# Smaller bucket units, 16-bit places and other route one-hots in a graph layer's edge counting

**Trace summary.** How to read it: one execution, slowest core, us unless ns; L and a number is a source line. 1 busy time by engine, 2 the same in 40 slices (tenths; PEclk the granted TensorE clock), 3 DMA queues, 4 the chain that set the end, 5 groups by cost and what they waited for, 6 DMA issues and landing times.

```text
span 435.1 us, 7346 instructions
## 1 busy us (share of the span) xinstructions
PE 407.6 (94%) x2498; PEld 347.1 (80%) x2498; DVE 334.8 (77%) x871; ACT 180.3 (41%) x315; POOL 109.4 (25%) x96
## 2 busy tenths in 40 slices
PE   2589999999999998997999999999999999999997
PEld 1377777797888787876888777999999888888664
DVE  7889999979658799585877998356889567657783
ACT  2664464227446643623356443434443121221361
POOL 3500000000522232121323121266695002222020
PEclk9999999999999999998999999999999999999999
DMA  7924662311221211101211101346655200000034
GB/s 200 261 82 127 195 183 78 99 50 35 70 76 34 65 30 44 50 31 43 72 48 48 49 26 46 96 121 211 217 167 184 71 2 1 2 0 2 0 94 144
DMA packets 19747, 36.47 MB, mean 84 GB/s; under 512 B 2632, under 2 KB 3132, under 8 KB 19718
## 3 DMA queue, kind: packets, MB, share of 16 engines
q1 hardware_dynamic: 17442, 32.05, 25.6%
q10 hardware_dynamic: 2276, 4.05, 3.2%
HBM read 33.54 MB, written 2.56 MB: 83 GB/s over the span
## 4 chain that ended last, share of the span: by engine, by line
PE 72%; DVE 15%; DMA 5%; ACT 4%; issue 2%; SPq 1%; ACTq 0%; DVEq 0%
PE ps L1231 19%; PE ps L1232 18%; PE ps L1233 18%; PE ps L1537 4%; DVE prob L985 3%; DMA x_sb<-in_x 3%; DMA f_raw<-in_ffn_weights 2%; PE ps L1349 2%; PE ps L1424 2%; DVE junk_late L880 2%; PE ps L1370 2%; DVE k_sb L953 2%; DVE pt_lo L993 2%; DVE exp_a L983 2%; DVE score L964 1%
## 5 line engine op out<-in xcount | busy, mean ns | idle before, releaser
L349 POOL TENSOR_TENSOR w_lo<-w_raw,w_hi 128x512 fp32r<-128x512 f32 x36 | 50.6, 1411 | 222.0 <-ACT w_hi L390 222.0
L1231 PE MATMUL ps<-w_hi,act_hi 128*125 128x512 f32 x240 | 98.6, 411 | 1.0 <-ACT counts L493 0.7
L1232 PE MATMUL ps<-w_lo,act_hi 128*125 128x512 f32 x240 | 95.7, 399 | 0.0
L1233 PE MATMUL ps<-w_hi,act_lo 128*125 128x512 f32 x240 | 95.5, 398 | 0.0
L390 ACT ACTIVATE w_hi<-w_raw 128x512 fp32r<-128x512 f32 x52 | 32.7, 632 | 57.7 <-PE ps L1233 56.3
L1231 PEld LDWEIGHTS ps<-w_hi,act_hi 128*125 128x125 f32 x240 | 45.4, 189 | 11.3 <-issue 1.2
L1233 PEld LDWEIGHTS ps<-w_hi,act_lo 128*125 128x125 f32 x240 | 45.0, 188 | 11.7
L1232 PEld LDWEIGHTS ps<-w_lo,act_hi 128*125 128x125 f32 x240 | 45.2, 188 | 9.8
L1231 PE MATMUL ps<-act_hi,w_hi 128*128 128x312 f32 (+1 forms) x128 | 39.7, 310 | 0.0
L1232 PE MATMUL ps<-act_lo,w_hi 128*128 128x312 f32 (+1 forms) x128 | 39.1, 306 | 0.0
L1233 PE MATMUL ps<-act_hi,w_lo 128*128 128x312 f32 (+1 forms) x128 | 39.1, 306 | 0.0
(11 more groups left out here) (201 smaller groups left out, 850.9 us busy)
## 6 DMA issues: line engine op xcount, KB each, us to landing
w_raw<-in_weights SPq DMA_DIRECT2D x80, 256.0 KB, 2.8
f_raw<-in_ffn_weights SPq DMA_DIRECT2D x18, 256.0 KB, 3.4
f_raw<-in_ffn_weights ACTq DMA_DIRECT2D x14, 256.0 KB, 2.9
x_sb<-in_x SPq DMA_DIRECT2D x5, 448.0 KB
out<-x_sb SPq DMA_DIRECT2D x9, 224.0 KB
alr_first<-in_a_lr SPq DMA_DIRECT2D x1, 448.0 KB
bias_sb<-in_bias SPq DMA_DIRECT2D x1, 448.0 KB
x_sb<-in_x SPq DMA_DIRECT2D x5, 52.0 KB
```

The costliest lines, as they stand in the source:

```text
L349: pool.tensor_tensor(w_lo[:, s, :], w_raw[:, s, :], w_hi[:, s, :].bitcast(f32), ALU.subtract).then_inc(w_ready, 1)
L1231: pe.matmul(dst, a[0], b[0], start=first, stop=False)
L1232: pe.matmul(dst, a[0], b[1], start=False, stop=False)
L1233: return pe.matmul(dst, a[1], b[0], start=False, stop=last)
```

**Timings so far.**

- time, median of 3 runs: 435.91 us (435.83 to 437.76)
- span of the profiled execution: 435.1 us
- TensorE busy: 407.6 us (94%)
- VectorE busy: 334.8 us (77%)
- ScalarE busy: 180.3 us (41%)
- GpSimd busy: 109.4 us (25%)
- the edges' places on VectorE, three passes over 1,200 elements: from 34.53 to 39.69 us
- unit columns on VectorE: from 62.45 to 65.58 us
- count matmuls: from 89.73 to 100.25 us

**Computes.**

```python
def _L0_gnn_ref(h, W, a_l, a_r, src, dst):          # N = 625, E = 10000, HEADS = 4
    z = jnp.einsum('ni,hif->nhf', h, W)
    el = jnp.einsum('nhf,hf->nh', z, a_l)
    er = jnp.einsum('nhf,hf->nh', z, a_r)
    e = jax.nn.leaky_relu(el[src] + er[dst], NEG_SLOPE)
    m = jax.ops.segment_max(e, dst, num_segments=N)
    ex = jnp.exp(e - m[dst])
    s = jax.ops.segment_sum(ex, dst, num_segments=N)
    alpha = ex / s[dst]
    out = jax.ops.segment_sum(alpha[:, :, None] * z[src], dst, num_segments=N)
    return out.reshape(N, HEADS * OUT_FEAT)
...
xn = _layernorm(x, axis=-1)
x = x + _L0_gnn_ref(xn, ...) + _L0_mix_ref(xn[None], ...)[0]     # linear attention, 16 heads, D = 1024
x = x + _L0_ffn_ref(_layernorm(x, axis=-1)[None], ...)[0]        # ternary weights, quantised input
```

**Modification.** A unit becomes one tile of 128 slots: 15 buckets padded to 128 make at most 93 units (94 tiles, an even number) in place of 54 units and 108 tiles. Each unit still takes one register of TensorE's, so each now serves one matmul. The places are 16-bit integers with a folded addition in place of a reduction. The route one-hots of the tiles, weighted by the code, were two operations for a batch of 8 edge columns; they are now one operation for each edge column, eight a batch. The unit columns are computed on GpSimd on one partition, in place of VectorE. The parts of the diff that bear on the work:

```diff
@@ -33,10 +33,9 @@
 
     SPART = (N + 2) // 3
     NB = NT * 3
-    UT = 2
-    USLOTS = UT * 128
-    UNITS = (E + NB * (USLOTS - 1)) // USLOTS
-    TILES = UNITS * UT
+    SLOTS = 128
+    UNITS = (E + NB * (SLOTS - 1)) // SLOTS
+    TILES = UNITS + UNITS % 2
     ULOAD = 4
     UPAD = (UNITS + ULOAD - 1) // ULOAD * ULOAD
     BATCH, TWO = 8, 2
@@ -90,8 +89,8 @@
 
         bucket_iota = at("bucket_iota", [P, NB, ET], f16, AREA)
         member = at("member", [P, NB * ET], f16, AREA + 2400)
-        upto = at("upto", [P, 1 + NB * ET], f32, AREA + 4800)
-        place = at("place", [P, NB, ET], f32, AREA + 9632)
+        upto = at("upto", [P, 2 + NB * ET], i16, AREA + 4800)[:, 1:]
+        place = at("place", [P, NB, ET], i16, AREA + 9632)
         edge_t = at("edge_t", [P, 10, ET], f32, AREA + 14432)
         edge_i = at("edge_i", [P, 2, ET], i32, AREA + 17632)
         edge_v = at("edge_v", [P, ET], i16, AREA + 18272)
@@ -334,10 +335,12 @@
             pool.memset(zeros[:], 0.0).then_inc(zeros_in, 1)
             pool.iota(count_iota[:], [[1, SPART], [0, TWO]], base=0, channel_multiplier=0,
                       allow_small_or_imprecise_dtypes=True).then_inc(consts, 1)
+            pool.iota(tile_iota[:], [[1, UPAD]], base=0, channel_multiplier=0,
+                      allow_small_or_imprecise_dtypes=True).then_inc(consts, 1)
             pool.memset(ones[:], 1.0).then_inc(consts, 1)
             pool.memset(ones_h[:], 1.0).then_inc(consts, 1)
             pool.memset(ident[:], 0.0).then_inc(consts, 1)
-            pool.wait_ge(consts, 4)
+            pool.wait_ge(consts, 5)
             pool.affine_select(out=ident[:], in_=ident[:], compare_op=ALU.not_equal, fill=1.0, base=0,
                                pattern=[[-1, 128]], channel_multiplier=1).then_inc(consts, 1)
             pool.affine_select(out=below[:], in_=ones_h[:], compare_op=ALU.is_gt, fill=0.0, base=0,
@@ -351,6 +354,32 @@
 
             lo_quad(0)
             pool.memset(kv_blocks[:], 0.0).then_inc(kv_zero, 1)
+
+            def unit_columns():
+
+                u = [unit_t[:, i, :] for i in range(5)]
+                pool.wait_ge(ranked, 4)
+                for b in range(NB):
+                    pool.tensor_scalar(unit_b[:, b, :], tile_iota[:1, :], bucket[:1, 2, b:b + 1], None,
+                                       ALU.is_ge).then_inc(cols, 1)
+                for i, (n, m) in enumerate([(7, 8), (4, 4), (2, 2), (1, 1)]):
+                    pool.wait_ge(cols, NB + i)
+                    pool.tensor_tensor(unit_b[:, :n, :], unit_b[:, :n, :], unit_b[:, m:m + n, :], ALU.add).then_inc(cols, 1)
+                pool.wait_ge(cols, NB + 4)
+                pool.tensor_scalar(u[0], unit_b[:, 0, :], float(NB - 1), 0.0, ALU.min, ALU.max).then_inc(cols, 1)
+                pool.wait_ge(cols, NB + 5)
+                pool.tensor_scalar(u[1], u[0], 0.5, -0.25, ALU.mult, ALU.add).then_inc(cols, 1)
+                pool.tensor_scalar(u[2], u[0], float(SPART), 0.0, ALU.mult, ALU.add).then_inc(cols, 1)
+                pool.wait_ge(cols, NB + 7)
+                pool.tensor_scalar(u[3], u[1], MAGIC, MAGIC, ALU.add, ALU.subtract).then_inc(cols, 1)
+                pool.wait_ge(cols, NB + 8)
+                pool.tensor_scalar(u[4], u[3], float(512 - 2 * SPART), 0.0, ALU.mult, ALU.add).then_inc(cols, 1)
+                pool.wait_ge(cols, NB + 9)
+                pool.tensor_tensor(u[4], u[4], u[2], ALU.add).then_inc(cols, 1)
+                pool.wait_ge(cols, NB + 10)
+                pool.tensor_copy(unit_col[:], u[4]).then_inc(cols_ready, 1)
+
+            unit_columns()
             pool.wait_ge(w_lo_z, ZU)
             pool.sem_inc(w_ready, ZU)
             with pool.Fori(1 + ZU // QUAD, EARLY // QUAD) as q:
@@ -709,41 +738,32 @@
                 dve.wait_ge(ranked, 4)
                 dve.tensor_tensor(b[4], b[2], b[1], ALU.subtract).then_inc(ranked, 1)
                 dve.wait_ge(ranked, 5)
-                dve.tensor_scalar(b[5], b[4], float(USLOTS), -1.0, ALU.mult, ALU.add).then_inc(ranked, 1)
+                dve.tensor_scalar(b[5], b[4], float(SLOTS), -1.0, ALU.mult, ALU.add).then_inc(ranked, 1)
                 dve.wait_ge(ranked, 6)
-                dve.tensor_tensor(b[6], b[5], b[3], ALU.add).then_inc(ranked, 1)
+                dve.tensor_tensor(base_t[:], b[5].rearrange("p (b o) -> p b o", o=1).broadcast_to([P, NB, TWO]),
+                                  b[3].rearrange("p (b o) -> p b o", o=1).broadcast_to([P, NB, TWO]),
+                                  ALU.add).then_inc(ranked, 1)
                 dve.wait_ge(ranked, 7)
-                dve.tensor_tensor(place[:], upto[:, 1:].rearrange("p (b e) -> p b e", e=ET),
-                                  bucket[:, 6, :].rearrange("p (b o) -> p b o", o=1).broadcast_to([P, NB, ET]),
+                dve.tensor_tensor(place.rearrange("p b (e t) -> p b e t", t=TWO),
+                                  upto[:, 1:].rearrange("p (b e t) -> p b e t", e=ET // TWO, t=TWO),
+                                  base_t.rearrange("p b (o t) -> p b o t", o=1).broadcast_to([P, NB, ET // TWO, TWO]),
                                   ALU.add).then_inc(ranked, 1)
                 dve.wait_ge(ranked, 8)
                 dve.tensor_tensor(place[:], place[:], member.rearrange("p (b e) -> p b e", e=ET),
                                   ALU.mult).then_inc(ranked, 1)
                 dve.wait_ge(ranked, 9)
-                dve.reduce_sum(edge_t[:, 0, :], place.rearrange("p b e -> p e b"), axis=AX.X).then_inc(ranked, 1)
-                dve.wait_ge(ranked, 10)
+
+                for i, (n, m) in enumerate([(7, 8), (4, 4), (2, 2)]):
+                    dve.tensor_tensor(place[:, :n, :], place[:, :n, :], place[:, m:m + n, :], ALU.add).then_inc(ranked, 1)
+                    dve.wait_ge(ranked, 10 + i)
+                dve.tensor_tensor(edge_t[:, 0, :], place[:, 0, :], place[:, 1, :], ALU.add).then_inc(ranked, 1)
+                dve.wait_ge(ranked, 13)
                 dve.tensor_scalar(edge_t[:, 1, :], edge_t[:, 0, :], 1.0 / 128, 0.5 / 128 - 0.5, ALU.mult, ALU.add).then_inc(ranked, 1)
-                dve.wait_ge(ranked, 11)
-                dve.tensor_scalar(edge_c[:], edge_t[:, 1, :], MAGIC, MAGIC, ALU.add, ALU.subtract).then_inc(ranked, 1)
-                dve.wait_ge(ranked, 12)
-                dve.scalar_tensor_tensor(edge_p[:], edge_c[:], -128.0, edge_t[:, 0, :], ALU.mult, ALU.add).then_inc(ranked, 1)
-
-            def unit_columns():
-
-                u = [unit_t[:, i, :] for i in range(4)]
-                dve.tensor_tensor(unit_b[:], bucket[:, 2, :].rearrange("p (o b) -> p o b", o=1).broadcast_to([P, UPAD, NB]),
-                                  count_iota[:P, :UPAD, 0:1].broadcast_to([P, UPAD, NB]), ALU.is_le).then_inc(ranked, 1)
                 dve.wait_ge(ranked, 14)
-                dve.reduce_sum(u[0], unit_b[:], axis=AX.X).then_inc(ranked, 1)
+                dve.tensor_scalar(edge_t[:, 2, :], edge_t[:, 1, :], MAGIC, MAGIC, ALU.add, ALU.subtract).then_inc(ranked, 1)
                 dve.wait_ge(ranked, 15)
-                dve.tensor_scalar(u[0], u[0], float(NB - 1), None, ALU.min).then_inc(ranked, 1)
-                dve.wait_ge(ranked, 16)
-                dve.tensor_scalar(u[1], u[0], 0.5, -0.25, ALU.mult, ALU.add).then_inc(ranked, 1)
-                dve.tensor_scalar(u[2], u[0], float(SPART), None, ALU.mult).then_inc(ranked, 1)
-                dve.wait_ge(ranked, 18)
-                dve.tensor_scalar(u[3], u[1], MAGIC, MAGIC, ALU.add, ALU.subtract).then_inc(ranked, 1)
-                dve.wait_ge(ranked, 19)
-                dve.scalar_tensor_tensor(unit_col[:], u[3], float(512 - 2 * SPART), u[2], ALU.mult, ALU.add).then_inc(cols_ready, 1)
+                dve.scalar_tensor_tensor(edge_p[:], edge_t[:, 2, :], -128.0, edge_t[:, 0, :], ALU.mult, ALU.add).then_inc(ranked, 1)
+                dve.tensor_copy(edge_t[:, 3, :], edge_v.bitcast(f16)[:]).then_inc(ranked, 1)
 
             def route_onehots(i):
 
@@ -758,9 +778,10 @@
                     return count_iota[:P, :n, :].rearrange("p (o n) t -> p o n t", o=1).broadcast_to([P, BG, n, TWO])
 
                 dve.tensor_tensor(route_p[:, slot], counted(128), of(edge_p, 128), ALU.is_equal).then_inc(routes, 1)
-                dve.tensor_tensor(route_c[:, slot], counted(TILES), of(edge_c, TILES), ALU.is_equal).then_inc(routes, 1)
-                dve.wait_ge(routes, 3 * i + 2)
-                dve.tensor_tensor(route_c[:, slot], route_c[:, slot], of(edge_v.bitcast(f16), TILES), ALU.mult).then_inc(routes, 1)
+                for j in range(BATCH):
+                    e = BATCH * i + j
+                    dve.tensor_scalar(route_c[:, slot, j, :], tile_iota[:, :TILES], edge_t[:, 2, e:e + 1], edge_t[:, 3, e:e + 1],
+                                      ALU.is_equal, ALU.mult).then_inc(routes, 1)
 
             def decode():
 
@@ -781,6 +802,8 @@
                 slot, g = i % OHSLOTS, min(BATCH, TILES - BATCH * i) // TWO
```

(44 more changed lines are left out.)

**After the run.** Slower: a run takes 4.2% more time than it did.

The changed kernel takes 453.85 us (451.2 to 456.6, 4 runs) beside 435.87 us of the kernel before: 1.042 times the time, 95% interval 1.038 to 1.046. It is slower, and outside the range. The rest fits TensorE's clock: the executions of 455.8 and 456.6 us had a mean granted clock of 0.977, the profiled one 0.989. As an estimate, the clock costs the share of it that was not granted, times the span: in the execution of 456.6 us 0.023 x 454.8 us, in the profiled one 0.011 x 449.4 us, a difference of 5.5 us where the spans differ by 5.4. What brought the clock down in them no trace shows.

The account below looks back on a forecast made before the run. The prediction took TensorE to bound the stretch from 24 to 101 us and booked nothing for VectorE. Count matmuls -1.4, route matmuls -0.2 and register loads +0.6 summed to -1.0 us, giving 434.9 us, range 433.2 to 438.6.

Parts of the forecast that it names:

- That TensorE bounds and never waits for VectorE: Between 24 and 101 us: behind the first transposes TensorE waits 0.3 us for a copy, 0.7 for counts, never for VectorE.
- a follower: VectorE, nearly full at 24 to 101 us, idles 2.9 us for one-hot slots; about 12 us saved there, booked as nothing.
- what the 16-bit places save: On VectorE, the 16-bit places may save 2 of their 5 us; booked as nothing.
- The other savings that were counted: On VectorE: unit columns leaving it, 3 us, and 14/108 of the count one-hots, 2.9 us; booked as nothing.
- Eight short operations a batch for perhaps 8 us in all: VectorE's route columns: two passes of 6.0 + 6.1 us become eight short operations a batch, perhaps 8 us.
- The unit columns on GpSimd were taken as gone: The unit columns leave VectorE, saving it 3 us, booked as nothing.
- Ten more groups of register loads for 0.6 us: On TensorE in the count stage: ten more register-load groups for the unit columns cost an estimated +0.6 us.
- The strongest counter-case in the prediction: Count stage: if each one-matmul register needs 0.192 us, 15.2 us for 10.35, kernel 440.8 us; slower by over 0.5%: 0.17.
- a count matmul costs 0.096 us: TensorE's count stage: 108 matmuls become 93 at 0.096 us each, -1.4 us.
- the one-hots of the count: On VectorE, 14/108 of the 13.4 + 8.8 us of count one-hots go, 2.9 us; booked as nothing.
- The 80 route matmuls with 14 of 108 columns fewer: On TensorE: the 80 route matmuls lose 14 of 108 columns, an estimated -0.2 us.

Follow-up runs that it names:

- the one with other forms of the route column: Changed kernel with unit columns on VectorE and four of ten route-column batches using constants, one scalar or 16 columns; 452.16 us in one run.

**Why the prediction was wrong.**

The prediction said 434.9 us with a range of 433.2 to 438.6; the kernel takes 453.85 us, 18 us more than before. Two causes make up that loss, nearly independent of one another.

**The main cause is a matter of two stages.** First, the count stage is long, because each column register now serves one matmul. With one-tile units alone in the kernel before it took 442.79 us, +7.3 us; with one register for two units, and the rest of the change in place, the count matmuls fell from 17.4 to 8.9 us and the kernel from 453.85 to 443.62 us (every second unit is then counted into another bucket, with the same work). Second, the count stage is late, because VectorE makes the route columns in eight operations a batch that take 1.73 us and up from start to start, in place of two that take 1.16 us. With the two operations back, the kernel took 445.5 us, 8.35 us less, and the count started at 89.8 us in place of 98.2. With both undone and the unit columns on VectorE again it took 436.21 us, 1.001 times the time of before (0.999 to 1.003).

**That TensorE bounds and never waits for VectorE: true of the kernel before, and no proof of slack. This step failed.** The prediction read VectorE as a follower, since it stands idle 2.9 us for a one-hot slot, and so booked all that changes on VectorE as nothing. From VectorE's timeline of the kernel before:

```profile
61.92 0.61 DVE L763 TENSOR_TENSOR route_c<-route_c,edge_v 125x864 f16<-125x864 f16 x1
...
90.69 0.68 DVE L791 TENSOR_TENSOR onehot_d<-count_iota,slot_d 128x1000 f16<-128x1000 f16 x1 [2.86 <-PE ps L1349]
```

The idle time lies at 87.8 to 90.7 us. In the route stage VectorE's last operation ends at 62.53 us, and the 24 matmuls that read the last three batches start at 62.61 us, 0.05 us each: the last batch was wanted at 63.4 us. The slack was 0.9 us, which is less than one batch. The sum should have been made up to that point, not over the whole: ten batches at 2.33 us for 1.77 are +5.6 us, GpSimd's hold some +3.3 us (with its work on VectorE the route one-hots ended that much sooner), and of what the 16-bit places save only 1.1 us arrives there, since VectorE then waits 1.78 us for ScalarE's split. That makes +7.8 us; the trace has the last route operation end 7.5 us later, and the run had begun 0.3 us sooner. The other savings that were counted, the unit columns and the count's one-hots, lie behind this point and were rightly booked as nothing.

**Eight short operations a batch for perhaps 8 us in all: mis-sized, 20.1 us by busy time, at least 17.3 us from start to start.** The 0.1 us apiece is what such an operation costs with constants (0.094 us measured at this width). The two scalars that it reads per partition cost 0.12 us together, so it is 0.215 us. The Trainium skill, "VectorE: DVE Perf Modes", section "The TRN2 errata — SBUF-src ops pay a fixed extra latency per instruction", says that a fixed cost goes with each instruction and that many small tiles pay it each time. The trace agrees in kind: 16 columns in place of 94 save 0.02 us of 0.215.

**The unit columns on GpSimd were taken as gone; they were not.** While GpSimd ran its 26 operations (18.1 us, for 6.4 us on VectorE), VectorE's eight route operations took 3.23 us for 1.80 and two weight splits 2.11 us for 1.29. GpSimd's comparisons took 0.65 us each for 0.18 on VectorE; of these 0.50 us are its own, as three that ran while VectorE stood idle show. The Trainium skill, "SBUF — State Buffer", section "SBUF: two separate sides", says that VectorE and GpSimd share a pair of ports that one of them locks for a whole instruction, and names VectorE operations with two inputs in SBUF among those affected. The trace agrees: with GpSimd at work an operation of that form took 2.12 us for 0.68, and with its work moved away none was slow. The route operations, which read one tensor and two scalars, were held up as well. It is a part of the lateness and not the main cause: undone by itself it changed 453.85 to 453.37 us, which is within the spread of the executions. In the traces VectorE's route operations then ended 3.3 us sooner, but the columns on VectorE made TensorE wait 1.3 us for a weight split, and 1.9 us were left.

**Ten more groups of register loads for 0.6 us: mis-sized, the largest miss on TensorE's own side.** Measured it is 17.4 - 93 x 0.096 = 8.5 us. The strongest counter-case in the prediction named the mechanism (440.8 us if a unit costs the sequencer 0.192 us) and got a chance of at most 0.17. The records of TensorE's queue have the price, in the trace of the kernel before too: a load of four registers takes 0.33 us and the register operations of successive units start 0.115 us apart. From the changed kernel (start us, operation, and of a load the us it takes):

```
101.605 TENSOR_LOAD 0.328        101.991 FUSED_REGOPS
102.106 FUSED_REGOPS             102.221 FUSED_REGOPS
102.336 FUSED_REGOPS             102.451 TENSOR_LOAD 0.329
```

Four units take 0.39 + 4 x 0.115 = 0.85 us. Before, four units were eight matmuls of 0.77 us, so the sequencer was already the slower of the two, and only the 28 units loaded early kept it ahead to the end: in the trace of the kernel before its lead over the matmuls is 1.7 us at the 28th unit and 0.6 us at the 54th. So a stage without gaps was no sign of a cheap load; a lead was being used up. With 28 early units the stage comes to 2.8 + 65 x 0.212 = 16.6 us, and the trace has 17.4: some groups of four stand up to 1.00 us apart in place of 0.85.

**What the waits then cost again.** Behind each of the two stretches in which TensorE waited most, its granted clock is 0.50 (1.2 GHz) for 3.4 us, and the projections' matmuls take 0.43 us for 0.23, about 1.7 us apiece; the kernel before has no such stretch ahead of the count stage. Only the second of them delays the count: behind the first, TensorE still waits 3.1 us for the last two batches of route columns, and without it would have waited longer. So the lateness adds up: VectorE's last route operation comes 7.5 + 0.3 us later, counted from the first projection, less 0.9 us of slack, and with 1.7 us for the clock that is 8.6 us. Measured are 8.3 + 0.3 = 8.6 us.

**What held:** a count matmul costs 0.096 us where no register holds it up (93 take 8.9 us), the one-hots of the count save VectorE 3.3 us of busy time (13.4 + 0.6 + 8.8 + 0.4 before, 11.2 + 0.8 + 7.4 + 0.5 after; 2.9 were forecast), and this saving is worth nothing to the end, since TensorE reads the slots later. The 80 route matmuls with 14 of 108 columns fewer start 0.045 us apart for 0.050, which saves 0.4 us where 0.2 were forecast.

**What to carry to other kernels.**

An engine that nobody waits for may still be just in time: look in the timeline for the distance between when its last piece is ready and when it is used, and sum a change's terms up to that point, stage by stage. When a change makes fewer but separately addressed pieces, price the sequencer's work a piece (here 0.21 us with a dynamic column) against the engine's work a piece (0.10 us), and remember that a stage without gaps may live on a lead. Here two wide operations over the same data (1.16 us) beat eight narrow ones that need one pass (1.73 us), and work moved to GpSimd was not free for VectorE.

**What the runs showed of the hardware.**

- VectorE's compare-and-multiply on 94 half-precision columns starts every 0.094 us with constants, 0.215 us with two per-partition scalars, and without the multiplication 0.155 us with one; the width from 16 to 94 columns adds 0.02 us.
- A load of four registers from SBUF by TensorE's sequencer takes 0.33 us, and a unit's register operation 0.115 us from start to start, of which the record itself shows 0.037; a stage of 0.096 us matmuls with one address each runs at 0.215 us a matmul.
- Work of GpSimd on a single partition (1 x 96 elements) slows VectorE's operations on 125 partitions as far as from 0.68 to 2.12 us, and is itself slowed: a comparison on GpSimd starts every 0.50 us while VectorE stands idle, and takes 0.65 us on average over all 15, for 0.18 on VectorE.
- At half clock (granted 0.50) a projection matmul takes 0.43 us for 0.23. The clock fell behind stretches in which TensorE was busy 1.47 of 3.50 us and 0.55 of 3.60 us, and came back 3.4 us later; behind the long count stage it fell too in the traces of the kernel with one-tile units alone (0.50 for 6.6 us) and of the one with other forms of the route column (0.50 for 10.2 us), and in those with the wide route operations or the unit columns on VectorE (3.4 us each), but not in the changed kernel's.
